# The start of a fused attention and FFN kernel: the prologue's queues rewritten, four pieces of work moved between engines

## The diff under test

- The fourth repeat (tile 3) is made by VectorE instead of ScalarE, in two halves of two copies each (repeat_last_heads). The first eight stack transposes wait for the first half alone, the ninth for the second; POOL's split_low(1) and its first rotation wait for both.
- TensorE runs another 40 of the matmuls on constants ahead of the first stack transpose (stay_ready).
- The order of the prologue is new. The first four stack transposes come right behind the projections of batch 0, the tables C after them, then the first fill, and only then the first projection of batch 1. The projections of batch 2 stand behind all 20 fills of batch 0: the first just ahead of nm, the other three between the first fills of batch 1.
- Batch 1's low parts are made by POOL, between its rotation steps (first_low_part, after the steps 4, 8 and 10 and at the end), instead of VectorE.
- The rounding of batch 2's x is made by ScalarE, behind the last eviction of V of batch 0 (split_high_2), instead of POOL.
- place_ones stands behind the last stack (R 15) instead of at nm.
- In the loop, the third and fourth high and low part of batch 2 come one slot later, and so does the first quarter of its stack (QUARTER_AT is for all batches from 2 on).

```diff
-HIGH_2_AT, LOW_2_AT = [-40, -39, -38, -37], [-39, -38, -37, -36]
+HIGH_2_AT, LOW_2_AT = [-40, -39, -37, -36], [-39, -38, -36, -35]
-QUARTER_AT = [-34, -30, -25, -20]
+QUARTER_AT = [-33, -30, -25, -20]
 PROLOGUE = [
-    ("QK", 0, 0), ("QK", 0, 1), ("QK", 0, 2), ("QK", 0, 3), ("C", 0, 0), ("C", 0, 1), ("R", 0, 0), ("R", 0, 1), ("QK", 1, 0),
-    ("R", 0, 2), ("R", 0, 3),
-    ("F", 0, 0), ("R", 0, 4), ("QK", 1, 1), ("F", 0, 1), ("R", 0, 5), ("F", 0, 2), ("R", 0, 6), ("F", 0, 3), ("R", 0, 7),
-    ("H", 1, 0), ("F", 0, 4), ("V", 0, 0), ("V", 0, 1), ("QK", 1, 2),
-    ("F", 0, 5), ("R", 0, 8), ("QK", 1, 3), ("H", 1, 1), ("F", 0, 6), ("R", 0, 9), ("V", 0, 2), ("V", 0, 3), ("F", 0, 7),
-    ("R", 0, 10), ("F", 0, 8), ("R", 0, 11), ("F", 0, 9), ("H", 1, 2),
+    ("QK", 0, 0), ("QK", 0, 1), ("QK", 0, 2), ("QK", 0, 3), ("R", 0, 0), ("R", 0, 1), ("R", 0, 2), ("R", 0, 3),
+    ("C", 0, 0), ("C", 0, 1), ("F", 0, 0), ("QK", 1, 0), ("R", 0, 4), ("F", 0, 1), ("R", 0, 5), ("QK", 1, 1),
+    ("F", 0, 2), ("R", 0, 6), ("F", 0, 3), ("R", 0, 7), ("F", 0, 4), ("H", 1, 0), ("QK", 1, 2), ("V", 0, 0), ("V", 0, 1),
+    ("F", 0, 5), ("R", 0, 8), ("F", 0, 6), ("R", 0, 9), ("H", 1, 1), ("QK", 1, 3), ("F", 0, 7),
+    ("R", 0, 10), ("F", 0, 8), ("R", 0, 11), ("F", 0, 9), ("V", 0, 2), ("V", 0, 3), ("H", 1, 2),
     ("F", 0, 10), ("R", 0, 12), ("F", 0, 11), ("R", 0, 13), ("H", 1, 3), ("F", 0, 12), ("R", 0, 14),
-    ("F", 0, 13), ("R", 0, 15), ("F", 0, 14), ("QK", 2, 0),
-    ("F", 0, 15), ("QK", 2, 1), ("F", 0, 16), ("F", 0, 17), ("F", 0, 18), ("F", 0, 19), ("QK", 2, 2),
-    ("nm", 0, 0), *[("F", 1, f) for f in range(FIRST_FILLS)], ("QK", 2, 3),
+    ("F", 0, 13), ("R", 0, 15), *[("F", 0, f) for f in range(14, FILLS)], ("QK", 2, 0), ("nm", 0, 0),
+    ("F", 1, 0), ("QK", 2, 1), ("F", 1, 1), ("F", 1, 2), ("QK", 2, 2), ("F", 1, 3), ("F", 1, 4), ("QK", 2, 3),
 ]
+LOW_1_AFTER = [4, 8, 10]
...
             split_high(1)
-            pool.wait_ge(rope, 3 * NT)
+            pool.wait_ge(fourfold_d, 2)
             split_low(1)
             for n in range(3 * NT):
                 rope_transposed(pool, nc.gpsimd, 1, n)
-            split_high(2)
+                if n in LOW_1_AFTER:
+                    first_low_part(LOW_1_AFTER.index(n))
+            first_low_part(NT - 1)
             split_low(2)
...
+            def split_high_2():
+                act.wait_ge(xT_in, 3 * 16)
+                wait_made(act, "V", 0, V_LAST)
+                act.wait_ge(x_split, 4)
+                nc.scalar.activation(xh[0][:], xT_sb[:], ACT.Copy).then_inc(x_split, 1)
...
+            def repeat_last_heads(half):
+                t = NT - 1
+                dve.wait_ge(rope, 3 * NT)
+                groups = slice(HH * half, HH * half + HH)
+                dst = fourfold[t].rearrange("p (a g r d) -> p a g r d", a=2, r=ROWS // DH, d=DH)
+                rot = qk_rot[:, t, :].rearrange("p (a g d) -> p a g d", a=2, d=DH)
+                for a in range(2):
+                    last = nc.vector.tensor_copy(dst[:, a, groups], rot[:, a, groups, None, :].broadcast_to(
+                        [P, HH, ROWS // DH, DH]))
+                last.then_inc(fourfold_d, 1)
...
                 if i == 0:
-                    pe.wait_ge(fourfold_s, NT)
+                    pe.wait_ge(fourfold_s, NT - 1)
+                    pe.wait_ge(fourfold_d, 1)
+                elif i == HH:
+                    pe.wait_ge(fourfold_d, 2)
...
             for op, b, i in PROLOGUE:
+                if (op, i) == ("R", 0):
+                    stay_ready(WARM_UP)
```

More of the change, by code:

```diff
@@ L332, in attention_phase @@
         fourfold_s = sem("fourfold_s")
+        fourfold_d = sem("fourfold_d")
         rep_h = sem("rep_h")
@@ L415, in rope_transposed @@
                 if b == 1 and p == 0:
-                    engine.wait_ge(fourfold_s, NT)
+                    engine.wait_ge(fourfold_s, NT - 1)
+                    engine.wait_ge(fourfold_d, 2)
                     for i in range(2):
@@ L593, in split_low, with first_low_part @@
                                         ALU.subtract).then_inc(x_split, 1)
+            def first_low_part(i):
+                pool.wait_ge(qkT_h, i + 1)
+                nc.gpsimd.tensor_tensor(part_l[:, i, :], qk_rot[:, i, :], part_h[:, i, :].bitcast(f32),
+                                        ALU.subtract).then_inc(qkT_l, 1)
             def keep_causal(block, n):
@@ L804, in _ @@
                     high_replica(i)
+                    if i == 15:
+                        place_ones()
                 elif op == "V":
                     ev_v(b, i)
+                    if i == V_LAST:
+                        split_high_2()
                 elif op == "C":
@@ L812, in _ @@
                 elif op == "nm":
-                    place_ones()
                     ev_nm(b)
@@ L817, in _ @@
                 if op == "QK" and b == 0 and i >= 2:
-                    for t in {2: (0,), 3: (1, 2, 3)}[i]:
+                    for t in {2: (0,), 3: (1, 2)}[i]:
                         repeat_heads(t)
@@ L1003, in _ @@
                         rope_op(dve, nc.vector, b, 3 * i + k)
+                    if i == NT - 1:
+                        for half in range(2):
+                            repeat_last_heads(half)
                 elif op == "R":
@@ L1007, in _ @@
                     block_max(b, i)
-                elif op == "H":
-                    low_part(b, i)
                 elif op == "nm":
@@ L1288, in other, with stay_ready @@
                     output_product(b, i)
+            def stay_ready(n):
+                for _ in range(n):
+                    nc.tensor.matmul(mx_ps[:, 0, 0:2 * P], mask_b[:, 0, :], mask_b[:].rearrange("p n k -> p (n k)"),
+                                     start=True, stop=True)
             pe.wait_ge(idb_s, 4)
-            for _ in range(WARM_UP):
-                nc.tensor.matmul(mx_ps[:, 0, 0:2 * P], mask_b[:, 0, :], mask_b[:].rearrange("p n k -> p (n k)"),
-                                 start=True, stop=True)
+            stay_ready(WARM_UP)
             for op, b, i in PROLOGUE:
+                if (op, i) == ("R", 0):
+                    stay_ready(WARM_UP)
                 if op == "R":
```

## What the kernel has to compute

```python
q = (x @ Wq.T).reshape(B, S, 16, 16).transpose(0, 2, 1, 3)   # k and v alike
q, k = _apply_rope(q), _apply_rope(k)
scores = jnp.where(causal, jnp.einsum('bhqd,bhkd->bhqk', q, k) / 4, -jnp.inf)
out = jnp.einsum('bhqk,bhkd->bhqd', jax.nn.softmax(scores), v)
x = _layernorm(x + out.transpose(0, 2, 1, 3).reshape(B, S, 256) @ Wo.T)

h = silu(x @ w_gate) * (x @ w_up)
x = _layernorm(x + _sparsify_2to4(h) @ w_down)      # the two largest of each four are kept
```

## Baseline

| | |
|---|---|
| runs of the kernel | 747.91, 755.97, 759.02 us; median 755.97 |
| profiled execution | 755.6 us, of which the span from first to last instruction is 753.9 us |
| mean granted clock of TensorE in it | 0.932 of full speed |
| TensorE busy | 673.1 us (89% of the span) |
| VectorE busy | 566.0 us (75%) |
| ScalarE busy | 412.4 us (55%) |
| POOL busy | 319.5 us (42%) |

### One profiled run, no edit

The page is one execution under the profiler, slowest core; times in us unless marked ns, Lnnn a source line. Parts: engine busy times, 40 slices in busy tenths (PEclk is TensorE's granted clock), DMA queues, the critical chain, the costliest instruction groups (busy, mean ns, idle before and its releaser), DMA issues. The chain is left out here.

```text
span 753.9 us, 13714 instructions
## 1 busy us (share of the span) xinstructions
PE 673.1 (89%) x5200; PEld 495.3 (66%) x5200; DVE 566.0 (75%) x822; ACT 412.4 (55%) x583; POOL 319.5 (42%) x314
## 2 busy tenths in 40 slices
PE   6688888999999999988978998399999999999984
PEld 5555554556566565654645566388888898989874
DVE  5497766677677786865755629797989889898975
ACT  5542366576767768664665665453554545353522
POOL 3386478576876777622223322204040404223030
PEclk9797599899999999997989999599999999999996
DMA  4037445445564554542610101300202011010101
GB/s 122 29 78 169 127 139 140 129 123 176 141 170 145 156 169 129 160 142 66 226 57 29 60 2 57 112 28 1 85 0 84 28 56 56 28 56 1 57 0 57
DMA packets 48815, 67.61 MB, mean 90 GB/s; under 512 B 6456, under 2 KB 27448, under 8 KB 48760
## 3 DMA queue, kind: packets, MB, share of 16 engines
q1 hardware_dynamic: 47860, 65.23, 29.5%
q10 hardware_dynamic: 900, 1.64, 0.8%
HBM read 43.12 MB, written 23.07 MB: 88 GB/s over the span
## 5 line engine op out<-in xcount | busy, mean ns | idle before, releaser
L900 DVE TENSOR_REDUCE bmax<-mx_ps 128x8 f32<-128x1024 f32 (+1 forms) x148 | 180.8, 1222 | 90.0 <-PE mx_ps L1173 89.1
L751 ACT ACTIVATE prob<-ex_ps 128x1024 f32<-128x1024 f32 x160 | 164.1, 1025 | 86.4 <-PE ex_ps L1203 82.6
L596 POOL TENSOR_SCALAR_AFFINE_SELECT prob<-prob 128x512 f32<-128x512 f32 x128 | 89.5, 713 | 135.7 <-ACT prob L751 135.7
L1220 PE MATMUL pv_ps<-prob,v_sb 128*32 128x512 f32 (+3 forms) x1024 | 90.4, 476 | 1.6 <-POOL prob L596 1.6
L1158 PEld LDWEIGHTS mx_ps<-mask_b,half_id 64*128 64x128 bf16 x592 | 17.1, 95 | 88.8 <-DVE bmax L900 76.0
L1158 PE MATMUL mx_ps<-mask_b,half_id 64*128 64x128 bf16 x592 | 47.0, 239 | 30.7 <-DVE bmax L900 28.1
L1449 POOL TENSOR_TENSOR hm_l<-v_sb,hm_h 128x2048 fp32r<-128x2048 f32 x4 | 18.5, 4618 | 105.6 <-ACT hm_h L1503 105.6
L1449 POOL TENSOR_TENSOR k_st<-v_sb,q_st 128x2048 fp32r<-128x2048 f32 x4 | 18.8, 4708 | 79.5 <-ACT q_st L1503 79.5
L1220 PEld LDWEIGHTS pv_ps<-prob,v_sb 128*32 128x32 f32 x1024 | 27.6, 116 | 31.2 <-issue 24.9
L1489 ACT ACTIVATE qk_raw<-ex_ps 128x512 f32<-128x512 f32 x28 | 16.6, 591 | 49.5 <-PE ex_ps L1680 49.5
L1173 PE MATMUL mx_ps<-k_st,q_st 48*128 48x512 f32 (+3 forms) x248 | 41.9, 396 | 0.0
(11 more groups left out here) (253 smaller groups left out, 1992.1 us busy)
## 6 DMA issues: line engine op xcount, KB each, us to landing
y_sb<-x SPq DMA_DIRECT2D x12, 512.0 KB, 4.0
xT_sb<-xT SPq DMA_DIRECT2D x8, 512.0 KB, 4.1
q_st<-q_parts SPq DMA_DIRECT2D x32, 128.0 KB, 2.7
k_st<-k_parts SPq DMA_DIRECT2D x32, 128.0 KB, 2.8
x<-y_sb SPq DMA_DIRECT2D x8, 512.0 KB, 3.3
xh<-x SPq DMA_DIRECT2D x8, 512.0 KB, 4.0
q_parts<-qk_rot SPq DMA_DIRECT2D x14, 256.0 KB, 3.1
k_parts<-qk_rot SPq DMA_DIRECT2D x14, 256.0 KB, 2.8
```

The lines of the kernel that those rows point to most:

```text
L596: nc.gpsimd.affine_select(out=block, in_=block, compare_op=ALU.is_ge, fill=0.0, base=0, pattern=[[0, n], [1, P]], channel_multiplier=-1).t ...
L751: nc.scalar.activation(out, ex_ps[:], ACT.Exp).then_inc(ex_act, 1)
L900: nc.vector.tensor_reduce(out=out, in_=src, axis=AX.X, op=ALU.max).then_inc(mx_read, 1)
L1220: last = nc.tensor.matmul(pv_ps[32 * g:32 * g + 32, P * kt:], v_sb[b % 2][:, kt, G4 * j + g, :], probs(g), start=kt == 0, stop=kt == 2, sk ...
```

## Forecast, written ahead of the run

TensorE paces steady attention, so the loop's start decides: the first product with V comes 10.9 or 8.5 us earlier, taken as 9.4, giving 755.6 - 9.4 = 746.2 us; range 738.5 to 753.5.

## On the chip

The kernel now needs 1.1% less time.

The changed kernel takes 747.42 us (median of 4 runs, 744.29 to 748.71) against 756.87 for the kernel before (4 runs, 747.91 to 759.02). The medians divide to 0.9875; the ratio on record is 0.9893, 95% interval 0.9847 to 0.994, which is 4.5 to 11.6 us. That is clear of no change and within 2%, and the time is 1.2 us above the forecast of 746.2. The profiled execution took 746.24 us.

What follows compares the result with a forecast made beforehand.

Steps and rivals of the forecast that it cites:

- Stage 1: Opening, counted from VectorE's last rotation to its first maximum; first maximum forecast at 26.7 us, 4.05 us earlier.
- POOL's wait for the copies: Opening: POOL's subtraction for batch 1 waits for VectorE's second half, ending at 25.4 us, ahead of the projection needing it (26.5).
- Stage 2: Batch 0's maxima, first maximum to negation: 31.3 us VectorE work plus 4.9 waits, negation at 62.9, 8.8 us earlier.
- three waits that I had named: VectorE's waits during batch 0's maxima: 1.6 us for the fifth stack, 1.3 for the sixth fill, 1.3 for the thirteenth stack.
- Stage 3: From the negation to the first product with V, forecast to start at 81.9 or 84.3 us, depending on TensorE's clock.
- eviction of the maxima: After the negation, ScalarE evicts the transposed maxima at once, its row loads already issued; 1.5 us sooner than before.
- (a): Loop start: TensorE, waiting 2 to 3 us for the mask, falls to 1.2 GHz, costing 2 to 4 us; 749.5; chance 0.20.
- two branches: Batch 2's first projection at high or low clock: first product with V 10.9 or 8.5 us earlier, low a little likelier.
- (b): Clock holds 2.4 GHz from the opening; start up to 3 us sooner, first slots gain 1 to 2; 741.5; chance 0.13.
- (c): First loop slots wait for masks and stacks, giving back 6 us of the earlier start; 752.2; chance 0.10.
- (d): Slower: batch 1's first fill waits for its stack, cover 0.7 us, delaying rotation and masks; 757.6; chance 0.05.

Runs made afterwards that it cites:

- e5: The changed kernel with the old order of the opening (tables before stacks, batch 1's first projection between second and third stack); 751.34 us, ratio 0.9943 to the kernel before.
- e2: The changed kernel with batch 1's low parts back on VectorE; 748.36 us, ratio 0.9916 to the kernel before.
- e4: The changed kernel with batch 2's projections in their old places in the order; 740.55 us, ratio 0.9884 to the kernel before.
- e6: The kernel before with only batch 1's four low parts moved to POOL; 756.15 us, ratio 1.0016 to the kernel before.
- e11: The changed kernel with only the first causal mask moved ahead of POOL's last three rotation steps for batch 2; 741.08 us, ratio 0.9814 to the kernel before.
- e7: The changed kernel with the first mask ahead of POOL's last three rotation steps and idle matmuls up to the loop; 737.19 us, ratio 0.9771 to the kernel before.
- e10: The changed kernel with groups of eight zero-adding matmuls in nine loop slots without projection work, nothing else; 735.45 us, ratio 0.9764 to the kernel before.
- e1: The changed kernel without the second 40 matmuls; 744.72 us, ratio 0.9867 to the kernel before.
- e3: The changed kernel with all four head repeats on ScalarE; 744.06 us, ratio 0.9859 to the kernel before.
- e9: The kernel before with groups of eight zero-adding matmuls in loop slots without projection work; 744.66 us, ratio 0.9874 to the kernel before.

## Review

### Why the prediction was right, and where its terms were not

**Stage 1** was to shrink by 4.05 us and shrank by 4.51, as the first stack and the maximum show (21.8 and 26.7 forecast, 21.52 and 26.38 measured). I had priced VectorE's copies at 0.61 us by the earlier trace rows; four of them took 1.43, 0.36 each. The Trainium skill, "VectorE: DVE Perf Modes", section "Mode 2×_2P — use both read ports for one tensor", has such copies at two elements a cycle. My estimate from it for a half, about 0.6 us, stands nearer to the 0.72 measured than my 1.2. The error moved little: the first stack waited for VectorE anyhow, until about 20.62 + 0.72 = 21.34, and the second 40 matmuls, 4.54 us and not 5.84, ended before that, at 20.57. POOL's wait for the copies was hidden, as I said; e5 shows that this holds in the new order alone.

**Stage 2** was forecast as 31.3 us of VectorE's work and 4.9 of waits and measured as 31.46 and 4.63. The three waits that I had named are there: 1.48 us for the fifth stack (1.6 forecast), 0.98 for the sixth fill (1.3) and 1.25 for the thirteenth stack (1.3). So the account was right, and it came from walking all queues together. What such a sum does not give is the worth of a part. It has 4.0 us for the low parts and 0.7 (5.6 to 4.9) for everything that changes waits; undone one at a time, the low parts cost 1.5 us of this stage (e2) and the postponed projections 3.7 (e4), and together the stage shrank by 4.84. The two belong together: with low parts on POOL and the projections in their old places, POOL is late for QK(2,0), and VectorE's saved 3.7 us become 4.1 more of waiting (e6).

**Stage 3** has two values in the prediction, 84.3 - 62.9 = 21.4 at the low clock and 81.9 - 62.9 = 19.0 at the high one. QK(2,0) ran at the low clock, as I thought likelier (60.99 to 63.92), and the stage took 21.14, no less than before. The end of the maxima's transposes (63.9 or 64.9 forecast, 64.76 measured) and the end of the mask on POOL (81.9 or 84.3, and 83.46) fit. So does what holds the first exponential, the evictions that wait 5.30 us for POOL's fifth step; it came at 74.14, 1.0 later than forecast. One term was mis-sized: the eviction of the maxima was to come 1.5 us sooner behind the negation and came 0.4 sooner (2.34 against 2.72 us). ScalarE was free, but the transposes stood behind QK(2,0) at the low clock. Within the stage two more errors met: TensorE waited 1.06 us for the mask and not some 3, because the clock fell again at 75.9 us and the V tiles ran at 1.2 GHz. That was the mechanism of rival (a), but the fall ended at 82.3, before the first product, and so took cover away and not time; e11 and e7 show that with the mask out of the way it would be the bound. That 746.2 was met so closely, 746.24 in the profiled execution, is luck: runs of one kernel are up to 11 us apart, and 9.4 us was a middle between two branches, of which the one at the low clock came, with a first product 9.2 us earlier and not 8.5.

**The rivals.** (a) happened in part, as said, at little cost in this execution. In that of e10, whose start is the same, TensorE waited 1.97 us for the mask:

```profile
83.23 1.06 PE L1256 MATMUL pv_ps<-prob,v_sb 128*32 128x512 f32 x8 [1.97 <-POOL prob L605]
```

With the clock at 0.57 from 84 to 88 us, it took 47.1 us from the first exponential to batch 1's, instead of 45.7. In e1, e3 and e5, where the clock is also at 0.50 just behind the first product and at 1.00 from 94 us on, it took 47.9 to 48.3. So (a) costs next to nothing in one execution of this start and 1.5 to 2.6 us in others. (b) did not come by itself; e7 brings it about, and the start gains 5.5 us by it and the mask together, a little above that rival's 3 plus 1 to 2. (c), the gain given back in the loop, is out: the lead over the kernel before is 9.3 us at batch 1's first exponential, 9.4 at batch 6's and 9.4 in the span, and that of e10 over e9 6.0 at both. Two of POOL's steps were slow, 1.73 at 79.78 and 1.61 at 76.97, not eleven. (d) had a wider margin than I gave it: the low parts ended at 52.74 instead of 53.5, the stacks were issued at 55.66 instead of 56.8, and the first fill of batch 1 did not wait.

The second 40 matmuls I left open. The Trainium skill, "TensorE: Matmul & The Clock Gate", section "Part 4: PE-mode transpose", read strictly, would have them undone by the transposes behind them. The trace differs: the granted clock is 1.00 from 10 to 52 us, through the stack transposes from 21.52 on. It did fall at 52 us, where TensorE had made transposes and fills alone for 7 us and had also waited 1.90 us; which of the two did it is not shown. e1 puts their worth at 0.9 us of stage 1.

**What stays open.** The parts undone one at a time cost 1.1, 0.6, 1.2, 1.2 and 2.55 us at the first product, 6.7 of 9.3. Whether the rest is what they do together or the spread of the starts (8.1 instead of 9.3 by e9 and e10) is not shown; differences of 1 us are at the edge of what one execution tells. Batch 2's rounding on ScalarE, the earlier row loads and the later slots of batch 2 were not tried by themselves.

### What to carry to other kernels

Cut the start into stages at marks that one engine sets, count them from a common event, and forecast the queues together: an engine relieved of work gains only as far as its inputs come earlier too (e2), the engine that takes the work may be late with something else (e6), and what is moved behind a mark is paid there (e4). Before believing an ablation's total, see whether TensorE's clock did the same thing in both; a few matmuls that add zero where it would idle took these falls out of the comparison here, and were worth as much as the whole change.

### What the hardware showed that I had not expected

The clock inside the loop. In the changed kernel TensorE waits at a pair of slots, and the clock is 0.66 from 120 to 130 us; e10 has the matmuls of zero there and keeps 1.00. First the changed kernel, then e10, and the group of these matmuls in e10 (count, busy us, mean ns, idle before):

```profile
118.89 0.26 PE L1192 MATMUL mx_ps<-mask_b,half_id 64*128 64x128 bf16 x4 [1.09 <-DVE bmax L930]
120.78 0.50 PE L1192 MATMUL mx_ps<-mask_b,half_id 64*128 64x256 bf16 x4 [1.02 <-DVE bmax L930]
```

```profile
118.88 1.05 PE L1333 MATMUL pv_ps<-mask_b,zeros 128*128 128x256 bf16 x8
120.78 1.05 PE L1333 MATMUL pv_ps<-mask_b,zeros 128*128 128x256 bf16 x8
```

```profile
L1333 PE MATMUL pv_ps<-mask_b,zeros 128*128 128x256 bf16 x72 | 9.4, 274 | 0.0
```

The 72 matmuls (nine slots, where I had reckoned with some 45) are 9.4 us of TensorE's busy time. Those shown, 1.05 us a group, stand where the changed kernel waits 1.09 and 1.02 us; both kernels became about 1.3% faster with the 72.
